# Second layer of a two-layer graph network: q taken to the edges by one fp32 product per visit in place of three bf16 products

### What does this kernel compute?

```python
def _L1_gnn_ref(x, edge_index, edge_attr, Wq, bq, Wk, bk, Wv, bv, We, Wskip, bskip, W1, b1, W2, b2):
    ...
    q = (x @ Wq + bq).reshape(n, H, C)          # H = 4 heads of C = 32
    k = (x @ Wk + bk).reshape(n, H, C)
    v = (x @ Wv + bv).reshape(n, H, C)
    e = (edge_attr @ We).reshape(-1, H, C)
    kj = k[src] + e
    vj = v[src] + e
    alpha = jnp.einsum('ehc,ehc->eh', q[dst], kj) / np.sqrt(C)
    amax = jax.ops.segment_max(alpha, dst, num_segments=n)
    ...
    ex = jnp.exp(alpha - amax[dst])
    denom = jax.ops.segment_sum(ex, dst, num_segments=n)
    alpha = ex / (denom[dst] + 1e-16)
    agg = jax.ops.segment_sum(vj * alpha[:, :, None], dst, num_segments=n)
    out = agg.reshape(n, HID) + (x @ Wskip + bskip)
    ...
```

### What was edited?

q is kept as one fp32 table. The two ScalarE and two VectorE steps per unit of four blocks that cut q into further parts are gone from the stage between the layers. Each visit has one fp32 product with the transposed one-hot matrix, which is now written to SBUF in fp32. The buffer `sq_hot` moves from the arena into the freed space behind q; its place in the arena goes to the wider `hot_t`. A wait in the first group asks for all four writes of `joint_d`.

```diff
-        qs = sb("qs", [P, NBP, 3, F], bf16)
+        tables = sb("tables", [P, 3 * DC * P])
...
-        tables = qs[:, :, :, :].rearrange("p b t f -> p (b t f)").bitcast(f32)
-        assert 3 * DC * P <= NBP * 3 * F // 2
+        qs = tables[:, 0:NBP * F].rearrange("p (b f) -> p b f", b=NBP)
+        sq_hot = tables[:, NBP * F:NBP * F + G * P].rearrange("p (s n) -> p s n", s=G)
...
-        hot_t = carve(2 * G * P // 2, bf16).rearrange("p (k s n) -> p k s n", k=2, s=G)
-        sq_hot = carve(G * P).rearrange("p (s n) -> p s n", s=G)
+        hot_t = carve(2 * G * P).rearrange("p (k s n) -> p k s n", k=2, s=G)
...
-                        sp.wait_ge(s_jointd, 16)
+                        sp.wait_ge(s_jointd, 64)
...
-            for u in range(NU + 1):
-                if u < NU:
-                    (n, sl), k = blocks_of(u), u % 2
-                    if u >= 2:
-                        dve.wait_ge(s_n0act, act0["part1", u - 2])
-                    dve.wait_ge(s_n0act, act0["part0", u])
-                    tick("left1", u, V_.tensor_tensor(q_left[:, 0, k, 0:n, :], q_bank(u)[:, 0:n, 0:F], qs[:, sl, 0, :], ALU.subtract))
-                if u >= 1:
-                    (n, sl), k = blocks_of(u - 1), (u - 1) % 2
-                    if u >= 3:
-                        dve.wait_ge(s_n0act, act0["part2", u - 3])
-                    dve.wait_ge(s_n0act, act0["part1", u - 1])
-                    tick("left2", u - 1, V_.tensor_tensor(q_left[:, 1, k, 0:n, :], q_left[:, 0, k, 0:n, :], qs[:, sl, 1, :], ALU.subtract))
...
-            for u in range(NU + 2):
-                if u < NU:
-                    n, sl = blocks_of(u)
-                    act.wait_ge(s_n0pe, pe0["q", u])
-                    tick("skip", u, S_.activation(hs[:, sl, :], q_bank(u)[:, 0:n, F:2 * F], ACT.Copy))
-                    tick("part0", u, S_.activation(qs[:, sl, 0, :], q_bank(u)[:, 0:n, 0:F], ACT.Copy))
-                for t in (1, 2):
-                    if 0 <= u - t < NU:
-                        n, sl = blocks_of(u - t)
-                        act.wait_ge(s_n0dve, dve0[f"left{t}", u - t])
-                        tick(f"part{t}", u - t, S_.activation(qs[:, sl, t, :], q_left[:, t - 1, (u - t) % 2, 0:n, :], ACT.Copy))
+            for u in range(NU):
+                n, sl = blocks_of(u)
+                act.wait_ge(s_n0pe, pe0["q", u])
+                tick("skip", u, S_.activation(hs[:, sl, :], q_bank(u)[:, 0:n, F:2 * F], ACT.Copy))
+                tick("q", u, S_.activation(qs[:, sl, :], q_bank(u)[:, 0:n, 0:F], ACT.Copy))
...
-                        for t in range(3):
-                            ins = T_.matmul(bank(3)[:, m * F:(m + 1) * F], hot_t[:, p, HALF * j + m, :],
-                                            qs[:, bass.ds(b, 1), t, :].rearrange("p b f -> p (b f)"), start=t == 0, stop=t == 2)
+                        ins = T_.matmul(bank(3)[:, m * F:(m + 1) * F], hot_t[:, p, HALF * j + m, :],
+                                        qs[:, bass.ds(b, 1), :].rearrange("p b f -> p (b f)"), start=True, stop=True)
```

More of the change, by code:

```diff
@@ L209, in gnn_kernel @@
         rel_b, fits_b, key = (words[:, n * VC * P:(n + 1) * VC * P].rearrange("p (c e) -> p c e", c=VC) for n in range(3))
-        tables = qs[:, :, :, :].rearrange("p b t f -> p (b t f)").bitcast(f32)
-        assert 3 * DC * P <= NBP * 3 * F // 2
+        qs = tables[:, 0:NBP * F].rearrange("p (b f) -> p b f", b=NBP)
+        sq_hot = tables[:, NBP * F:NBP * F + G * P].rearrange("p (s n) -> p s n", s=G)
+        assert NBP * F + G * P <= 3 * DC * P
         key_e, low_e, wgt_e = (tables[:, n * DC * P:(n + 1) * DC * P] for n in range(3))
@@ L235, in gnn_kernel @@
         h2t = carve(NBP * F).rearrange("p (u n) -> p u n", u=NU)
-        q_left = carve(2 * 2 * U * F).rearrange("p (t k c f) -> p t k c f", t=2, k=2, c=U)
         kv_u = carve(2 * U * 2 * F).rearrange("p (k c f) -> p k c f", k=2, c=U)
@@ L458, in gnn_kernel @@
                                         ("mean", u + 3)) if n < NU and (f, n) != no_kv1]
-                        + [(f, n) for u in range(NU + 2)
-                           for f, n in (("skip", u), ("part0", u), ("part1", u - 1), ("part2", u - 2)) if 0 <= n < NU])
+                        + [(f, u) for u in range(NU) for f in ("skip", "q")])
         dve0 = numbered([("degree", 0), ("one", 0), ("rdeg", 0)]
-                        + [(f, u) for u in range(NU) for f in ("x1", "sum", "mu", "centre", "relu", "var", "rstd", "h2")]
-                        + [(f, n) for u in range(NU + 1) for f, n in (("left1", u), ("left2", u - 1)) if 0 <= n < NU])
+                        + [(f, u) for u in range(NU) for f in ("x1", "sum", "mu", "centre", "relu", "var", "rstd", "h2")])
         pe1 = numbered(ahead(["o_t"], ["w1", "w2"]))
@@ L1613, in _ @@
                 else:
-                    pe.wait_ge(s_n0act, act0["part0", u - 3])
-                    pe.wait_ge(s_n0dve, dve0["left1", u - 3])
+                    pe.wait_ge(s_n0act, act0["q", u - 3])
                 for c in range(blocks_of(u)[0]):
```

### Where does the old version spend its time?

One profiled execution on the slowest core, in us unless ns is written; L12 is line 12 of the kernel. 1 busy time (PEld: TensorE's weight loads), 2 busy tenths in 40 slices (PEclk: granted clock), 3 DMA queues, 4 the chain that ended last, 5 costly groups with the idle time before them and its releaser, 6 DMA issues.

```text
span 2226.0 us, 48951 instructions
## 1 busy us (share of the span) xinstructions
PE 1826.3 (82%) x13780; PEld 1625.4 (73%) x13781; DVE 1725.1 (77%) x3915; ACT 1132.5 (51%) x2551; POOL 881.6 (40%) x914
## 2 busy tenths in 40 slices
PE   1477999999999997788887888877887778878777
PEld 0367999999999995466776676666776666766654
DVE  7978999999999984357767777777777777777744
ACT  2334666666666665545545544555545455554522
POOL 2340000000000000677666667666676676766300
PEclk6678999999999998758767888878888788887865
DMA  2223111111111111543333333333333333333221
GB/s 75 56 54 25 38 38 38 38 38 38 38 38 37 37 37 52 173 120 106 103 96 103 104 98 108 108 102 106 99 107 108 99 109 99 107 109 98 67 67 29
DMA packets 163815, 172.41 MB, mean 77 GB/s; under 512 B 39150, under 2 KB 133224, under 8 KB 163718
## 3 DMA queue, kind: packets, MB, share of 16 engines
q0 software_dynamic: 42592, 114.12, 17.9%
q1 hardware_dynamic: 117092, 55.48, 10.0%
q10 hardware_dynamic: 4034, 1.84, 0.3%
HBM read 148.60 MB, written 23.52 MB: 77 GB/s over the span
## 4 chain that ended last, share of the span: by engine, by line
PE 54%; DVE 20%; ACT 12%; issue 10%; DMA 2%; SPq 1%; DVEq 1%; POOL 0%; ACTq 0%; POOLq 0%
PE acc L1696 16%; PE acc L1508 12%; PE acc L1488 10%; PE acc L1646 6%; ACT arena L1268 5%; DVE attic L1157 4%; DVE arena L1132 4%; ACT arena L1372 3%; DVE arena L1133 3%; DVE xs L1141 2%; PE acc L1640 2%; PE aside L1516 1%; ACT xs L1409 1%; DMA attic<-in_edge_attr 1%; PE acc L1586 1%
## 5 line engine op out<-in xcount | busy, mean ns | idle before, releaser
L748 POOL DMA_INDIRECT arena<-kv_d,arena x832 | 820.5, 986 | 1088.1 <-DMA kv_d<-arena 719.2
L1508 PE MATMUL acc<-arena 128*128 128x100 f32 x3200 | 397.2, 279 | 35.7 <-DVE arena L908 24.8
L1508 PEld LDWEIGHTS acc<-arena 128*128 128x128 f32 x3200 | 384.8, 197 | 37.5 <-issue 35.9
L908 DVE TENSOR_SCALAR arena<-iotas,arena 128x100 f32<-128x100 f32 x1600 | 409.4, 332 | 0.0
L1696 PE MATMUL acc<-attic,xs 128*128 128x132 f32 x1664 | 351.1, 395 | 57.4 <-DVE attic L1157 56.0
L1696 PEld LDWEIGHTS acc<-attic,xs 128*128 128x128 f32 x1664 | 326.1, 297 | 71.0 <-issue 70.6
L1662 PE MATMUL acc<-qs,arena 128*128 x2496 | 273.8, 237 | 90.6 <-DVE xs L1141 90.6
L1257 ACT ACTIVATE arena<-acc 128x400 f32<-128x400 f32 x400 | 179.7, 501 | 317.1 <-PE acc L1508 312.5
L1662 PEld LDWEIGHTS acc<-qs,arena 128*128 128x128 bf16 x2496 | 210.7, 100 | 170.6 <-issue 124.9
L1386 ACT ACTIVATE arena<-acc 128x1024 bf16<-128x1024 bf16 x104 | 106.5, 1024 | 424.4 <-PE acc L1640 412.2
L1488 PE MATMUL acc<-hs,arena 128*128 128x128 f32 x2500 | 320.2, 280 | 0.0
(11 more groups left out here) (286 smaller groups left out, 1611.9 us busy)
## 6 DMA issues: line engine op xcount, KB each, us to landing
arena<-kv_d,arena POOLq DMA_INDIRECT x832
attic<-attr_d SPq DMA_DIRECT2D x832, 16.0 KB
attic<-in_edge_attr SPq DMA_DIRECT2D x100, 128.0 KB, 2.2
attr_d<-arena SPq DMA_DIRECT2D x100, 128.0 KB
hs<-joint_d SPq DMA_DIRECT2D x260, 0.1 KB
kv_d<-arena SPq DMA_DIRECT2D x6, 512.0 KB, 2.9
x_d<-xs SPq DMA_DIRECT2D x1, 1792.0 KB, 6.8
skip_d<-hs ACTq DMA_DIRECT2D x1, 1792.0 KB, 7.5
```

The source lines that it names most:

```text
L748: pool.indirect_dma_start(out=kv_src[:, k, m, :, :].rearrange("p t f -> p (t f)"), out_offset=None, in_=kv_d, in_offset=bass.IndirectOffse ...
L908: ins = V_.tensor_scalar(key_hot[:, r, m, :], iotas[:, 1:KEYS + 1], key_ring[:, k, v:v + 1], wgt_ring[:, k, v:v + 1], ALU.is_equal, ALU.mult)
L1508: ins = T_.matmul(bank(2 * r + m // HALF)[:, m % HALF * KEYS:(m % HALF + 1) * KEYS], low_hot[:, r, m, :], key_hot[:, r, m, :], start=True, ...
```

### How fast was the old version?

| what | value |
|---|---|
| median of three runs | 2255.89 us |
| the profiled execution | 2227.78 us, span 2226.0 us |
| TensorE busy | 1826.3 us (82%) |
| VectorE busy | 1725.1 us (77%) |
| ScalarE busy | 1132.5 us (51%) |
| GpSimd busy | 881.6 us (40%) |
| mean granted TensorE clock, whole span | 0.842 |
| mean granted TensorE clock, 950 to 2180 us (the groups of layer 2) | 0.80 |
| chain that ended last, by engine | PE 54%, DVE 20%, ACT 12%, issue 10% |

### What happened to the run time?

Run time went down by 4.8%.

The changed kernel took 2140.64 us, the median of four runs (2116.63 to 2142.92), beside 2248.11 us for the kernel before on the same chip. The ratio is 0.9517, with a 95% interval of 0.9415 to 0.962: 4.8% faster, about 108 us, over twice what was forecast. Each ratio here compares only the fast executions of a kernel, those within 1.5% of its fastest, while a median is taken over all of them, so that a ratio need not be the quotient of the two medians beside it.

The account below looks back on a forecast made before the run. A loop between TensorE and VectorE was taken to bound each group. An earlier scatter (35 us) and the stage between the layers (up to 2.3) gave about 38 us, 2256 to 2218; 8 us for the clock gave 2210, range 2150 to 2262.

Parts of the forecast that it names:

- The direction, faster: Whole kernel: faster by over 2% was given a chance of 0.48, within 2% 0.42, slower by over 2% 0.10.
- the loop between TensorE and VectorE: In each group: scatter, transposes, edge terms, then VectorE's adds, product, reduction and messages, then the next scatter; said to bind.
- the term for the clock: Scatters: denser TensorE work may keep the clock up in some, 3.65 us at the lower clock against 2.06; 8 us counted.
- The second half of q: TensorE's q stage: 12 instructions in 1.60 us, bound by dispatch; with four addresses about 1.05 us, 0.55 less.
- this term of 35 us: Scatter start: TensorE's queue ends earlier, so the scatter starts about 0.45 us earlier in 78 groups, 35 us.
- The first half of q: TensorE's q stage: 1.06 us, hardly changes, and has slack of 0.55 us before VectorE takes its product.
- the strongest way to the other side: First half of q at lower clock: about 1 us to 2.05, 52 us over 104 groups, about 2272 us; slower by over 2%: 0.10.
- The stage between the layers: Ahead of the groups: loses up to 2.3 us of ScalarE work at its end.

### Why the kernel is 4.8% faster, and why the prediction fell short

The main cause is TensorE's clock. Before, 82 of the 104 scatters of layer 2 took over 3 us (3.65 us, where the same sixteen instructions take 2.06 us at full clock); with the change 29 do. The busy time of the scatters fell from 351.1 to 266.5 us. In the steady part eight groups took 92.15 us before and 85.33 after, and 6.5 of these 6.8 us are the scatters'. One fp32 product per visit gives the array more to do than three bf16 ones, and TensorE is then granted its full clock for more of the scatters behind it. Four runs show this without any fp32 q. With the kernel before left whole and three idle matmuls added ahead of each scatter, it took 0.943 of its time. With only one of q's three bf16 products it took 1.018 (a granted clock of 0.75, and all 104 scatters over 3 us), and the same with idle matmuls added 0.934. With a fourth bf16 product it took 0.956.

The rival reading is that a shorter pause ahead of the scatter raises the clock. The idle matmuls alone can't refute it, as they also fill the pause. Two runs speak against it: with the scatter's register offsets loaded ahead of the second half of q the pause fell from 0.78 to 0.35 us, and the granted clock stayed at 0.82 and 77 scatters slow; with the fourth bf16 product the pause stayed near 0.7 us and the clock rose to 0.89.

The prediction, step by step:

- The direction, faster, was right, and the loop between TensorE and VectorE was named rightly. The time was not: 2140.64 us lie below the range (2150 to 2262), and the gain of 108 us is over twice the 46 us that were forecast.
- **The step that failed is the size of the term for the clock.** The forecast allowed 8 us for denser work keeping the clock up in some scatters. The mechanism was right, the size was ten times too small: 53 scatters fewer at 1.6 us more each are 85 us. The price of a slow scatter was known (3.65 in place of 2.06 us). Not worked out was how many there were: the scatters' busy time of 351.1 us on the page before, divided by 104 groups, is 3.4 us, so that most of them were slow, and up to 137 us (351.1 less 104 x 2.06) hung on the clock.
- The second half of q was forecast to go from 1.60 to about 1.05 us because three address steps per visit, and not the array, set its length. It took 1.15 us. That three or four products per visit on three addresses take the same 1.6 to 1.7 us, and one product on one address 0.61 us, confirms the reading for the second half. The forecast of 1.05 us held for the full clock only: in 18 groups the second half met the lower clock and took 1.87 us or more.
- The scatter was forecast to start 0.45 us earlier in 78 groups, 35 us in all. It starts 0.40 us earlier in the median of those 78. The time for it is not as sure: with the same 0.40 us taken out of the kernel before, by loading the offsets earlier, eight groups took 92.16 us, after 92.15, and the kernel 0.995 of its time. With the clock unchanged at 0.82, an earlier scatter by itself gained next to nothing. What it is worth in the changed kernel, where the clock is up, no run isolates; but once the scatters' own busy time is taken off, eight groups got shorter by only 0.3 us more, 4 us over all groups, so that little is left for this term of 35 us. The kernel before with three idle matmuls ahead of the scatter keeps the late start (0.65 us) and still gets the whole gain.
- The first half of q was forecast unchanged, and the strongest way to the other side was that fp32 passes at the lower clock would stretch it from about 1 us to 2.05 and cost 0.5 us in all 104 groups, 52 us. At full clock the first half is nearly unchanged (1.06 us before, 1.06 to 1.16 after). At the lower clock it does take 1.9 to 2.1 us, and VectorE then waits for it, 0.79 us in a group of the steady part. This happened in 17 groups and not in all, and VectorE's wait for q rose from 9.0 to 24.7 us. So this danger was real and sized about rightly for one group, but it stayed rare. The edge terms as well met the lower clock more often (busy 229.5 us before, 242.3 after).
- The stage between the layers was forecast to become up to 2.3 us shorter at its end. From the last projection's end to the first transposes it went from 8.15 to 4.78 us, 3.4 us less. This was covered by something else: the projections ran at a granted clock of 0.53 in place of 0.97 (890 to 920 us), and the groups began 15.7 us later. Kernels that keep this stage exactly as it was (one bf16 product, with and without idle matmuls, the idle matmuls alone, four products) also began their groups at 945 to 949 us, and the one whose offsets were loaded earlier at 924; so the change is not the reason. What decides it is open. The groups by themselves got 100.5 us shorter, from 1241.7 to 1141.2 us.

The Trainium skill says of the clock, in "TensorE: Matmul & The Clock Gate", Part 1, that "the default state is throttled, and activity releases the throttle". The runs agree: with work removed from the q stage the granted clock fell from 0.82 to 0.75, with idle work added it rose to 0.94. The projections of q agree less plainly: TensorE was busy there without a break and was granted 0.50. The same page of the Trainium skill describes in "HAM oscillation — how this bites in real kernels" a kernel in which each wait brings the low clock back for the work behind it. Here too the slow scatters stand behind a wait, but with the wait cut from 0.78 to 0.35 us 77 of them stayed slow, after 82, so in this loop the length of the wait did not decide. By the Trainium skill, "FP8 and Floating Point Precision", TensorE Precision Notes, a full fp32 product makes four passes of the array. The trace agrees roughly: 0.25 us for an fp32 product and 0.07 us for a bf16 one of as many columns, from burst to burst.

### What carries over to other kernels?

Where TensorE is at its lower clock in the chain that ends last, price it before anything else: divide the busy time of that line by the number of its bursts and compare with a burst at full clock; the difference is the most that a change in the work ahead of it can give. A product removed from TensorE can then gain nothing or cost time (with two of q's three bf16 products left out the kernel took 1.018 of its time), and a useless one can earn it (0.943). Where bf16 matmuls at addresses from registers are bound by their address steps, as in the second half of q here, one fp32 product in place of several bf16 parts is nearly free as long as the clock is up.

### What did the runs show that was not expected?

- Idle matmuls of two identity matrices, whose result nobody reads, made the kernel before 5.7% faster (2142.47 beside 2271.51 us).
- In the second half of q each bf16 product cost little time by its array work: 12 in 1.63 us and 16 in 1.69 us, on the same 12 addresses.
- With the scatter's offsets loaded earlier and nothing else changed, an improvement of 0.40 us ahead of 78 scatters vanished: eight groups stayed at 92.15 us, and TensorE's busy time in 900 us rose from 724 to 739 us at an unchanged granted clock of 0.82, mostly in the transposes (53.4 to 70.8 us). A shorter pause on this engine is not a gain as long as the clock takes it back.
- TensorE can be at its lower clock while the trace shows it busy without a break: 0.50 in the projections of q from 900 to 930 us in the changed kernel, where the kernel before had 1.00 from 900 to 910 us, with the same matmuls.
- In the steady part of the changed kernel VectorE's wait of 0.79 us for the first half of q comes back every 85.3 us, once in eight groups: the level of the clock repeats with the loop, and is not scattered over it.
